# Graph transformer on one core: gates by tanh, square roots on GpSimd, and interleaved products in the node stage

### What is the reference?

```python
h = gelu(x @ Wi.T + bi)
for i in range(4):                                   # HID = 128, 8 heads of 16
    res = h
    q, k, v = (h @ Wq.T + bq)[dst], (h @ Wk.T + bk)[src], (h @ Wv.T + bv)[src]
    a = segment_softmax(sum(q * k) / 4, dst)
    out = segment_sum(a * v, dst)
    x_r = h @ Ws.T + bs
    beta = sigmoid(concat([out, x_r, out - x_r]) @ Wbeta.T)
    h = layer_norm(beta * x_r + (1 - beta) * out + res)
    h = gelu(h @ W1.T + b1) @ W2.T + b2 + h          # 128 -> 512 -> 128
x = layernorm(x + h @ Wo.T + bo)
msg = silu(concat([x[src], x[dst], rbf]) @ mw1 + mb1) @ mw2 + mb2
out = silu(concat([x, segment_mean(msg, dst)]) @ uw1 + ub1) @ uw2 + ub2
x = layernorm(x + layernorm(out) * g + b)
```

### Which lines change?

The gate becomes 0.5 + 0.5 tanh(logit / 2): Tanh on ScalarE with scale 0.5, and a multiply and an add on VectorE. The inverse deviations are computed on GpSimd as (variance + eps) to the power of -0.5, in two operations, for the rows, for the new x and at the end; Sqrt on ScalarE and the reciprocals on VectorE go. A small activation loads ScalarE's table ahead of the edge stage (Exp) and ahead of the node stage (Gelu). Each first product of a group is followed by a second product of the group ahead. Turning rows of a group moves between the second and the third block of keys. VectorE takes `differences`, `mixed`, the next group's `attended` and `normed` ahead of the addition of an earlier group. The last group's store is split in two.

```diff
+            def root(sums, out, nth):                       
+                pool.wait_ge(rooted, START + nth)
+                pool.tensor_tensor(guarded[:, :], sums, eps[:, :], ALU.add).then_inc(guard_set, 1)
+                pool.wait_ge(guard_set, START + nth + 1)
+                pool.tensor_tensor(out, guarded[:, :], half_power[:, :], ALU.pow).then_inc(rooted, 1)
+            def row_root(l, i, last):
+                pool.wait_ge(sums_ready, START + NI * l + i + 1)
+                root(st[5][:, :], st[6][:, :], nth_root(l, "row", i, last))
...
+STORES = [(BW * i, BW * (i + 1)) for i in range(NI - 1)] + [(NB - BW, NB - 2), (NB - 2, NB)]
...
+            def table_of(function, nth):                    # ScalarE
+                act.wait_ge(seeded, START + nth)
+                act.activation(table_seed[:, 1:2], table_seed[:, 0:1], function).then_inc(seeded, 1)
             def gate(l, i):
-                act.activation(beta[...], logit[...], ACT.Sigmoid).then_inc(act_ans, 1)
+                act.activation(beta[...], logit[...], ACT.Tanh, scale=0.5).then_inc(act_ans, 1)
             def feed(l, i):
                 for k in range(8):
+                    if i == 0 and k == 3:
+                        gate(l, 1)
...
+                if i + 2 < NI:
+                    gate(l, i + 2)
...
             def finish_group(l, i, last):                   # TensorE
                 if not last:
+                    pe.wait_ge(h_new, START + 2 * NI * l + 2 * i + 1)
+                    keys(l + 1, i, range(2))
+                    if i + 2 < NI:
+                        turn_rows(l, i + 2, last)
                     pe.wait_ge(h_new, START + 2 * NI * l + 2 * i + 2)
-                    keys(l + 1, i)
+                    keys(l + 1, i, range(2, BW))
...
                 turn_rows(l, 0, last)
-                expand(l, 0)
-                contract(l, 0, lambda: turn_rows(l, 1, last))
-                expand(l, 1)
+                for k in range(8):
+                    expand(l, 0, k)
+                turn_rows(l, 1, last)
                 for i in range(1, NI):
+                    for k in range(8):
+                        expand(l, i, k)
+                        contract(l, i - 1, k)
                     finish_group(l, i - 1, last)
-                    if i + 1 < NI:
-                        contract(l, i, lambda: turn_rows(l, i + 1, last))
-                        expand(l, i + 1)
-                    else:
-                        contract(l, i)
+                for k in range(8):
+                    contract(l, NI - 1, k)
...
             def mixed(l, i, step):                          # VectorE
                 dve.wait_ge(act_ans, START + r + 1)
+                step(dve.tensor_scalar(beta[:, group(i)], beta[:, group(i)], 0.5, 0.5, ALU.mult, ALU.add))
...
                 attended(l, 2, step)
-                attended(l, 3, step)
-                normed(l, 1, step)
+                normed(l, 1, step, last)
                 for i in range(2, NI):
-                    add_feed_forward(l, i - 2)
                     differences(l, i, step)
                     mixed(l, i, step)
+                    if i + 1 < NI:
+                        attended(l, i + 1, step)
+                    normed(l, i, step, last)
+                    add_feed_forward(l, i - 2)
                     finish_group(l, i - 2, step, last)
-                    normed(l, i, step)
-                    if i + 2 == NI - 1:
-                        attended(l, NI - 1, step)
```

More of the change, by code:

```diff
@@ L54 @@
 ROUNDS = 4
+STORES = [(BW * i, BW * (i + 1)) for i in range(NI - 1)] + [(NB - BW, NB - 2), (NB - 2, NB)]
+NS = len(STORES)
 START = (RING - 1) * NG + 1
@@ L63 @@
 ASKED = ((0, 0), (1, 0), (0, 1), (2, 0), (1, 1), (3, 0), (2, 1), (3, 1), (4, 0), (4, 1))
+LAST_ROOTS = (('row', 0), ('row', 1), ('row', 2), ('x', 0), ('row', 3), ('x', 1), ('row', 4), ('x', 2), ('x', 3), ('x', 4))
 PARTS = ((0, 3), (3, 6), (6, 9), (9, 12), (12, 14), (14, 16))
@@ L91, in build_program @@
         ident = sb("ident", [P, P])
-        eps = sb("eps", [P, 1])
+        table_seed = sb("table_seed", [P, 2])
+        half_power = sb("half_power", [P, BW])
+        eps = sb("eps", [P, BW])
+        guarded = sb("guarded", [P, BW])
+        x_root = sb("x_root", [P, BW])
         count = bank[4][:, 3 * P:4 * P]
@@ L179, in build_program @@
         hidden_last = oh_f[0:64, GW:2 * GW]
-        mean_of, var_of, dev_of, inv_of = [[oh_f[:, 2 * GW + (m * 2 * NI + n) * BW:2 * GW + (m * 2 * NI + n + 1) * BW]
-                                            for n in range(2 * NI)] for m in range(4)]
+        mean_of, var_of, inv_of = [[oh_f[:, 2 * GW + (m * 2 * NI + n) * BW:2 * GW + (m * 2 * NI + n + 1) * BW]
+                                    for n in range(2 * NI)] for m in range(3)]
         late_at = 2 * CH // STACK * P + STACK * HID
@@ L242, in build_program @@
         wo_ps, wo_ev, x_new = sem("wo_ps"), sem("wo_ev"), sem("x_new")
-        sums_ready, deviations_ready, x_sums, x_devs = sem("sums_ready"), sem("deviations_ready"), sem("x_sums"), sem("x_devs")
-        x_dev = sb("x_dev", [P, BW])
+        sums_ready, x_sums, seeded = sem("sums_ready"), sem("x_sums"), sem("seeded")
+        guard_set, rooted = sem("guard_set"), sem("rooted")
         x_ps, x_out, src_ps, dst_ps, pair_q, pair_s = sem("x_ps"), sem("x_out"), sem("src_ps"), sem("dst_ps"), sem("pair_q"), sem("pair_s")
@@ L251, in build_program @@
         hid_ps, hid_act, y_ps, y_ev = sem("hid_ps"), sem("hid_act"), sem("y_ps"), sem("y_ev")
-        var_ready, var_ans = sem("var_ready"), sem("var_ans")
+        var_ready = sem("var_ready")
         h_new, a_ps, a_ev, tab_out, post = sem("h_new"), sem("a_ps"), sem("a_ev"), sem("tab_out"), sem("post")
@@ L272, in build_program @@
         out_ready, out_sent = sem("out_ready"), sem("out_sent")
-        counted = [sums_ready, deviations_ready, x_sums, x_devs, in_ps, in_act, s_ps, q_ev, h_ev, f2_ps, wo_ps, wo_ev, x_new, x_ps, x_out, src_ps, dst_ps, r_ps, pair_q, pair_s, a_ev, a_ps, acc_done, part_ps, acc_scaled, acc_zero, act_ans, act_req,
+        counted = [sums_ready, x_sums, seeded, guard_set, rooted, in_ps, in_act, s_ps, q_ev, h_ev, f2_ps, wo_ps, wo_ev, x_new, x_ps, x_out, src_ps, dst_ps, r_ps, pair_q, pair_s, a_ev, a_ps, acc_done, part_ps, acc_scaled, acc_zero, act_ans, act_req,
                    alpha_done, alpha_turned, arg_done, b_done, bwd_one, bwd_two, carries_packed,
@@ L277, in build_program @@
                    ffn_ps, fwd_one, fwd_two, gap_done, h_new, composed, composed_kept, flag_ready, flag_ps, flag_out, mean_ready,
-                   mean_ps, mean_out, hid_ps, hid_act, y_ps, y_ev, var_ready, var_ans,
+                   mean_ps, mean_out, hid_ps, hid_act, y_ps, y_ev, var_ready,
                    max_done, node_done, ohT_made, oh_far, oh_made, sq_spread, one_set,
@@ L298, in landed, with nth_root @@
             return 16 * a_pass * l + (16 * G * (i + 1) - 16 * short if isinstance(i, int) else 16 * G * i + 16 * G)
+        def nth_root(l, what, i, last):
+            return NI * l + (LAST_ROOTS.index((what, i)) if last else i)
         def bc(ap, n):
@@ L365, in store_table @@
             def store_table(l):
[L366 to L369, removed]
+                for first, end in STORES:
+                    sp.wait_ge(a_ev, START + NB * l + end)
+                    sp.dma_start(kv_table[first * P:end * P, :].rearrange("(b p) k -> p b k", p=P),
+                                 kvst[:, first:end, :]).then_inc(tab_out, 16)
             def stage_first(l):
@@ L431, in _ @@
             sp.dma_start(fin, a["fin"]).then_inc(ld_basis, 16)
[L432 to L436, removed]
+            for first, end in STORES[:NI - 1] + [(NB - BW, NB - 1), (NB - 1, NB)]:
+                sp.wait_ge(pair_s, START + 2 * (end // BW) + (end % BW > 0))
+                sp.wait_ge(dst_ps, START + -(-end // BW))
+                sp.dma_start(src_table[first * P:end * P, :].rearrange("(b p) k -> p b k", p=P),
+                             kvst[:, first:end, 0:HID]).then_inc(tab_out, 16)
             with sp.Fori(1, FULL) as i:
@@ L473, in gather_chunk @@
                     pool.wait_ge(su_rstd, 16 * 2 * HEADS)
-                pool.wait_ge(tab_out, 16 * NI * (l + 1))
+                pool.wait_ge(tab_out, 16 * NS * (l + 1))
                 pool.wait_ge(idx_in[k], 16 * (turn + 1))
@@ L485, in gather_chunk, with x_root_of @@
                             .then_inc(kv_in[k][j], 16)
+            def root(sums, out, nth):
[6 more added lines that the diff above has]
+                root(st[5][:, :], st[6][:, :], nth_root(l, "row", i, last))
+            def x_root_of(i):
+                pool.wait_ge(x_sums, START + i + 1)
+                root(st[1][:, :], x_root[:, :], nth_root(L - 1, "x", i, True))
             def gather_rest(l, table, width):
@@ L489, in gather_rest, with gather_layer @@
                     gather_chunk(k, turn_of(l, FULL, k), l, table, width, min(CH, PLACES - (RING * FULL + k) * CH))
```

(88 more changed lines are left out.)

### What did one profiled run look like?

How to read it: one execution, slowest core, us unless ns; L and a number is a source line. 1 busy time by engine, 2 the same in 40 slices (tenths; PEclk the granted TensorE clock), 3 DMA queues, 4 the chain that set the end, 5 groups by cost and what they waited for, 6 DMA issues and landing times.

```text
span 5733.9 us, 106836 instructions
## 1 busy us (share of the span) xinstructions
PE 4375.9 (76%) x23116; PEld 3548.0 (62%) x23117; DVE 4083.6 (71%) x11222; ACT 2801.0 (49%) x6459; POOL 3832.8 (67%) x4041
## 2 busy tenths in 40 slices
PE   6777777777777777777777777777777777777777
PEld 4666666556666665566666655666666566666665
DVE  6878877868777777687778777777777744444444
ACT  2555555545555555355555554555555544444442
POOL 5777777357777772577777726777777167777771
PEclk7777777787777767877777677777777888888886
DMA  6444444234444442344444413444444122222220
GB/s 172 110 110 110 109 110 109 58 98 110 110 109 109 110 109 55 101 110 110 110 109 109 109 51 105 110 110 109 109 110 109 28 64 60 60 60 61 60 60 20
DMA packets 267194, 536.20 MB, mean 94 GB/s; under 512 B 116251, under 2 KB 148687, under 8 KB 266507
## 3 DMA queue, kind: packets, MB, share of 16 engines
q0 software_dynamic: 180992, 490.24, 32.2%
q1 hardware_dynamic: 78899, 35.88, 2.6%
q10 hardware_dynamic: 6936, 6.69, 0.3%
HBM read 512.40 MB, written 18.03 MB: 93 GB/s over the span
## 4 chain that ended last, share of the span: by engine, by line
POOL 61%; issue 24%; PE 6%; DVE 3%; POOLq 2%; DMA 2%; ACT 1%; SPq 0%; DVEq 0%; ACTq 0%
POOL slots L483 61%; PE bank L911 1%; PE bank L920 1%; PE bank L879 1%; DMA resets<-flat_rst 1%; DVE acc L1163 1%; POOLq L480 1%; POOLq L481 0%; ACT slots L631 0%; PE bank L764 0%; PE bank L746 0%; POOLq L469 0%; ACT L631 0%; PE bank L1041 0%; PE bank L1043 0%
## 5 line engine op out<-in xcount | busy, mean ns | idle before, releaser
L483 POOL DMA_INDIRECT slots<-kv_table,idx x3224 | 3063.6, 950 | 1384.9 <-issue 980.5
L764 PE MATMUL bank<-slots,oh 128*128 128x136 f32 (+1 forms) x8160 | 1529.4, 337 | 324.3 <-DVE acc L1163 319.1
L746 PE MATMUL bank<-qs,ohT 128*128 x8160 | 1645.1, 347 | 107.8 <-ACT ohT L508 37.0
L764 PEld LDWEIGHTS bank<-slots,oh 128*128 128x128 f32 x8160 | 1345.6, 238 | 446.0 <-DVE acc L1163 399.9
L746 PEld LDWEIGHTS bank<-qs,ohT 128*128 128x128 f32 x8160 | 1395.3, 249 | 309.0 <-issue 287.2
L1163 DVE TENSOR_TENSOR acc<-acc,bank 128x136 f32 (+1 forms) x4080 | 1188.7, 291 | 532.5 <-PE bank L764 185.2
L508 ACT ACTIVATE ohT<-bank,miss 128x512 f32<-128x512 f32 x1020 | 684.9, 682 | 1198.9 <-PE bank L738 1198.0
L483 POOL DMA_INDIRECT slots<-src_table,idx x806 | 762.2, 946 | 384.6 <-issue 245.3
L516 ACT ACTIVATE oh<-iota,rel_e 128x128 f32<-128x128 f32 x3200 | 972.8, 387 | 0.0
L1178 DVE TENSOR_TENSOR slots<-slots,bank 128x512 f32<-128x512 f32 x816 | 557.8, 684 | 84.6 <-DMA slots<-kv_table,idx 80.1
L1253 DVE TENSOR_TENSOR slots<-slots,bank 128x544 f32<-128x544 f32 x816 | 582.8, 715 | 12.9 <-PE bank L812 2.7
(11 more groups left out here) (256 smaller groups left out, 3947.2 us busy)
## 6 DMA issues: line engine op xcount, KB each, us to landing
slots<-kv_table,idx POOLq DMA_INDIRECT x3224
kv_table<-slots SPq DMA_DIRECT2D x20, 660.0 KB, 3.4
slots<-src_table,idx POOLq DMA_INDIRECT x806
resets<-flat_len ACTq DMA_DIRECT2D x51, 128.0 KB
idx<-src_e SPq DMA_DIRECT2D x255, 8.0 KB
terms<-flat_rel SPq DMA_DIRECT2D x255, 12.0 KB
resets<-flat_rst SPq DMA_DIRECT2D x2, 1551.0 KB
w<-in_w SPq DMA_DIRECT2D x8, 256.0 KB, 3.8
```

Of the source, the lines that this page charges most:

```text
L483: pool.indirect_dma_start(slots[:, k, t, 0:width], None, table, bass.IndirectOffsetOnAxis(ap=idx[:, k, t:t + 1], axis=0))\
L746: mm = pe.matmul(o, ohT[:, j % 2, t, :], qs[:, blocks[j * G + t], 0:HID], start=True, stop=basis is None)
L764: mm = pe.matmul(bank[6 + part % 2][:, o:o + width], oh[:, k % 2, t, :], slots[:, k, t, HID:HID + width], start=True, stop=True)
```

### How long did it take before?

| | before |
|---|---|
| median of three runs | 5736.83 us |
| profiled execution: its time, span | 5735.76 us, 5733.9 us |
| TensorE / VectorE / ScalarE / GpSimd busy, share of the span | 76% / 71% / 49% / 67% |
| chain that ended last: GpSimd / issue / TensorE / VectorE | 61% / 24% / 6% / 3% |
| node stage of the first layer, us from the start of the span | about 1102 to 1192 |

### What was expected?

Node stages between gathers bound the kernel, with VectorE limiting middle groups: about 8 us a stage, 24 for three, 2 or 3 in the last layer, about 1 at the end; 5736.8 - 27 = 5710 us, range 5688 to 5730.

### Did it help?

Change in run time: +0.40%.

| | before | after |
|---|---|---|
| median, runs of the same comparison | 5736.38 us (8 runs) | 5759.30 us (8 runs) |
| ratio to before, 95% interval | | 1.0040 [1.0029, 1.0051] |
| profiled execution: its time, span | 5735.76 us, 5733.9 us | 5757.45 us, 5755.4 us |

The change made the kernel 23 us slower. Forecast were 5710 us and a gain of 27.

A forecast was written before the change was run, and what follows sets the result against it.

The forecast's parts named there:

- The gain lies in the head: one Sqrt and one Gelu load on the chain, 2.3 us.: Head of each of three node stages: one Sqrt load and one Gelu load leave the chain, 2.3 us of about 8.
- a shift of the gate adds a little: Middle groups of the node stage: the gate's shift adds a little to VectorE's work, 12 us a group.
- It ends slower if a root takes 5 us or more.: Four stages and last layer's normalizations expose two to six GpSimd roots each; at 5 us or more, 5750 us; slower 0.08.
- About 0.6 us for the fuller interleave.: Node-stage group by TensorE and ScalarE alone: 0.99 + 3.23 us saved less about 0.6, from 14.0 to about 10.4 us.
- The last layer gives 2 or 3.: Last layer's node stage: paced by VectorE's second normalization, so it gains only 2 or 3 us.
- A shorter last store, by about 1.: End of each of three node stages: the last store, 3.75 us before, gets shorter by about 1 us.
- The end gives about 1.: End of the kernel: no reciprocals but one exposed root, a gain of about 1 us.
- the time from the last product to the next gather coming off the end whole: Between layers GpSimd's gathers stand still, so what the node stage saves, three times, comes off the end nearly whole.
- VectorE as the limit of the middle groups: Middle groups of a node stage: VectorE's in-order work and the wait for keys keep them near 13 to 14 us.
- the 3 us that the forecast had for the last group: Last group of each node stage: no 3.23 us of second products before it, a gain of about 3 us.

### Why was the prediction wrong?

**The main cause.** The change takes some 17 us of table loads a stage off ScalarE, makes VectorE, which goes through the rows in order, wait longer for a gate and for the roots, and in the last layer makes TensorE wait for VectorE. By what came back when each was taken away alone from the changed kernel (ratio to before 1.0040): the gate of the second group, which stands behind three Gelus, 17 us in the four stages (moved ahead of the first Gelu: 1.0011); the power in the roots on GpSimd, 14 us (left out: 1.0016); the new order in the last layer, 9 us (the order of before there: 1.0025). By their intervals each of the three is uncertain by some 8 us, so which is largest isn't settled by these times alone; the stages and the end of one traced execution each give 13.7, 10.1 and 6.4 us, in the same order. All three gone, the kernel takes 5722.58 us, 0.9973 of before: together they cost some 38 us, and the rest of the change gains some 15. Of these, the new order in the first three layers is 8.6 us by the stages (with the old order put back in all layers they were that much longer); how the loads and the split store share what is left was not tried. Without the power the rows are scaled by other numbers, so this kernel shows what the power costs and is no replacement.

**"The gain lies in the head: one Sqrt and one Gelu load on the chain, 2.3 us."** This step failed with the wrong sign: it counted what left the chain and put the waits that came at nothing. The two loads did stand on the chain before, 1.28 and 0.99 us in the second group's turn, and they are gone. But before, VectorE waited 0.37 us for the first Sqrt, and not at all for the second group's gate. After, it waits 1.75 us for the first root and 2.8 us for the gate, and has one operation of 0.2 us more, so the second group's mix starts 18.3 us after the stage's first division instead of 14.0. Its first products start at 28.0 us instead of 26.9, and the head got 1.1 us longer where 2.3 were to be won. In all four layers 21 loads for Sqrt and 16 for Sigmoid fell to none, and 20 for Gelu to at most one a stage, ahead of it. The Trainium skill (ScalarE: Activation LUTs, "What ACT_TABLE_LOAD costs") gives a load about 1283 ns and a drain of 1380 ns for every switch. The trace agrees on 1283 ns, and shows the next activation 0.02 us after a load, with no drain. And a load cost nothing where ScalarE had time until its input came: the first Sqrt's ended at 1105.15 us, and its input came at 1108.97.

**The gate was not in the prediction as a wait; it had only "a shift of the gate adds a little" to VectorE's work.** The diff puts the second group's gate behind the first three Gelus. At that point TensorE comes out of 12.1 us without a product and runs at half the clock (0.50 granted from 1112 to 1120 us), so the third Gelu ends only at 1119.25 us. VectorE was ready at 1116.57 us, the gate came at 1119.34. One line of the diff moved ahead gives back more than half of the loss, 13.7 us by the stages and 17 by the times.

**"It ends slower if a root takes 5 us or more."** Too high a bar. A root takes 0.2 + 1.2 us with 0.2 to 0.35 us of hand-over, 1.55 to 1.75 us of wait each, where Sqrt and reciprocal took about 0.6. It is paid where VectorE has nothing between the sum and the root: for two of the five row groups of a stage, and all five times the new x is normalized (7.8 us against 1.8 of wait and five reciprocals of 0.19). Many small exposures did what one large cost was thought to be needed for.

**"About 0.6 us for the fuller interleave."** This term of the middle groups was mis-sized. Sixteen products at full clock take 16 x 0.54 = 8.6 us, and 11.3 us where the first run at half the clock. Before, the eight first products with their Gelus took about 6 us and the second products partly filled the time in which the turned rows were copied. So a group by TensorE and ScalarE alone came to 11.8 us (the last repeat, whose chain is nearly all TensorE) and not to 10.4. In the first three stages the new order still gains 1.9 to 3.4 us: with the old order put back in all layers these stages were 94.9 to 95.6 us against 92.0 to 93.0.

**"The last layer gives 2 or 3."** It lost 15.3 us. There the order costs 6.4 us: with the old order in that layer alone the stage is 113.3 us instead of 119.7. Nothing fills TensorE's time after the rows are turned, the next addition stands behind VectorE's row work, TensorE idles 2.75 us, and the clock falls to 0.5. With spare products in these gaps the stage is 113.1 us, as short as with the old order, and the clock over the stage rises from 0.78 to 0.84 in both; so the order most likely costs through the clock. The Trainium skill (TensorE: Matmul & The Clock Gate, Part 1) says that the gate's resting state is the half rate and that activity lifts it. The traces agree: the granted clock is 0.50 behind the 12.1 us without a product in the head, and 1.00 from 4537 to 4607 us in the last stage before, where TensorE was busy most of the time. The other 8.9 us fit the waits: 5.0 more for the new x's roots (7.8 less 1.8 and five reciprocals), 2.6 for the gate, 1.1 for the first root. With the late gate and the power gone as well as the order, the stage is 101.9 us, 2.5 less than before the change.

**"A shorter last store, by about 1."** No. The last store was cut from 660 KB to 264 KB, and its landing took 3.9 us against 3.4 (medians of the changed kernel); on the chain it went from 3.75 to 4.47 us.

**"The end gives about 1."** It lost 4.0 us. VectorE's part of the end is 1.0 us longer (waits of 1.33 and 1.55 us for roots, eaten into by the missing reciprocals). The other 2.9 us lie between the last store's issue and the end of the span, 5.4 us against 2.5 before, and are the same in all kernels with the roots on GpSimd. Why stays open.

**What held.** The sum rested on the time from the last product to the next gather coming off the end whole, and on VectorE as the limit of the middle groups. The first held: the four stages and the end grew by 20.5 us and the span by 21.5. The second held for the first repeats, 13.2 and 12.3 us against the 13 to 14 forecast; the last one, 11.8 against 14.0 before, gave 2.2 of the 3 us that the forecast had for the last group.

### What carries over to other kernels?

Before work is taken off an engine that has time, ask what its results feed: small row-wise steps (a gate, a root) set the pace of the engine that waits for them, so where they stand in the other engine's order can matter more than what they cost there: here an activation of 0.2 us in the wrong place cost some 14 to 17. A hand-over with a 1.4 us operation on it is cheap once and dear fifteen times; count the places where nothing stands between the request and the use. And an interleave that leaves TensorE idle elsewhere can pay for it in clock: compare the granted clock in both traces before counting products.

### What did the runs show of the hardware?

- A power of 5 elements a partition takes 1.17 us on GpSimd, an addition of the same shape 0.19 us.
- A smaller store landed no sooner in the medians of the changed kernel (KB each, us to landing):

```profile
kv_table<-slots SPq DMA_DIRECT2D x16, 660.0 KB, 3.4
...
kv_table<-slots SPq DMA_DIRECT2D x4, 264.0 KB, 3.9
```

- Spare products made the kernel faster: 20 products that nobody reads (eight, two, four and three times two in idle times) shortened the last stage by 6.5 us. The whole took 1.0027 of the time before instead of 1.0040.
